# Spreading a cumulated log decay over partitions: DMA from a DRAM scratch in place of selector matmuls

### What is the reference?

```python
f_pre = soft_cap(x @ Wf.T + bf); i_pre = soft_cap(x @ Wi.T + bi)
def step(carry, inp):
    C, n, m = carry
    q_t, k_t, v_t, i_t, f_t = inp
    m_new = jnp.maximum(f_t + m, i_t)
    f_act = jnp.exp(f_t + m - m_new)
    i_act = jnp.exp(i_t - m_new)
    C = f_act[..., None, None] * C + i_act[..., None, None] * (k_t[..., :, None] * v_t[..., None, :])
    n = f_act[..., None] * n + i_act[..., None] * k_t
    qs = q_t * qk_scale
    num = jnp.einsum('bhk,bhkv->bhv', qs, C)
    qn = jnp.einsum('bhk,bhk->bh', qs, n)
    denom = jnp.maximum(jnp.abs(qn), jnp.exp(-m_new)) + 1e-06
    return ((C, n, m_new), num / denom[..., None])
```

### What does the change do?

The selector matmuls, their inputs, the split copies of d and the PSUM tile d_bc are removed. The queue of SyncE writes d (8 x 256) to a scratch tensor in DRAM and reads it back as four broadcasts to 32 partitions each (for the query decay) and one broadcast to 128 partitions (8 KB on each, 1 MB in all). VectorE adds the mask to four heads and both chunks in one operation, and the column term, which was part of that operation, goes in as the bias of ScalarE's exponential, now one for each head and chunk. The exponential of the query decay reads the loaded tile instead of PSUM and stands later in ScalarE's order. On VectorE the low part of the turned input stands ahead of the query decay in the prologue.

```diff
+        d_wide = sb("d_wide", [P, H, TOK])
+        d_scratch = nc.dram_tensor("cell_d_scratch", [H, TOK], F32, kind="Internal").ap()
-        d_bc = psum("d_bc", [P, HG, TOK])
+        xt_bank = [psum(f"xt_bank{i}", [P, 512]) for i in range(2)]
...
         @block.sync
+            def spread_d(n):
+                sp.wait_ge(S["chain"], n.count(CHAIN, D_SUMMED))
+                sp.dma_start(d_scratch, d_sum[:, :]).then_inc(S["d_written"], 16)
+                sp.wait_ge(S["d_written"], n.count(16, 16))
+                for j in range(HG):
+                    sp.dma_start(e_d[j * DK:(j + 1) * DK, n.parity],
+                                 d_scratch.rearrange("(g j) t -> j g t", j=HG)[j].partition_broadcast(DK)).then_inc(S["e_d_loaded"], 16)
+                sp.dma_start(d_wide[:, :, :].rearrange("p h t -> p (h t)"), d_scratch.rearrange("h t -> (h t)").partition_broadcast(P))\
+                    .then_inc(S["d_wide_loaded"], 16)
             def step(n, res, ln):
+                if res:
+                    spread_d(n + 1)
                 if ln:
                     sp.wait_ge(S["turned"], (n + 1).count(2, 2))
                     load_ln(n + 3)
...
         @block.scalar
             def e_d_evac(n):
-                act.wait_ge(S["exp_d_mm"], n.count(1, 1))
-                nc.scalar.activation(e_d[:, n.parity], wb[0][:, :], ACT.Exp).then_inc(S["e_d_done"], 1)
-            def decay_weights(n, g):
-                act.wait_ge(S["e_done"], n.count(4, 2 * g + 2))
-                nc.scalar.activation(wt[:, g], wt[:, g], ACT.Exp).then_inc(S["wt_done"], 1)
+                act.wait_ge(S["e_d_loaded"], n.count(16 * HG, 16 * HG))
+                nc.scalar.activation(e_d[:, n.parity], e_d[:, n.parity], ACT.Exp).then_inc(S["e_d_done"], 1)
+            def decay_weights(n, c, g):
+                act.wait_ge(S["e_done"], n.count(2, g + 1))
+                act.wait_ge(S["cols_done"], n.count(1, 1))
+                for j in range(HG):
+                    r = g * HG + j
+                    last = nc.scalar.activation(wt[:, g, j, c], wt[:, g, j, c], ACT.Exp, bias=cols[:, n.parity, c, r:r + 1])
+                last.then_inc(S["wt_done"], 1)
             def step(n, ahead, ln_ahead):
-                decay_weights(n, 0)
+                decay_weights(n, 0, 0)
                 if ahead:
                     q_evac(n + 1)
                     q_round(n + 1)
-                decay_weights(n, 1)
+                decay_weights(n, 0, 1)
                 if ahead:
                     k_evac(n + 1)
+                for g in range(G):
+                    decay_weights(n, 1, g)
                 if ahead:
                     v_evac(n + 1, 0)
                     og_evac(n + 1, 0)
                     e_cols(n + 1)
                     og_finish(n + 1, 0)
-                    e_d_evac(n + 1)
                     q_spread(n + 1)
                     v_evac(n + 1, 1)
+                    e_d_evac(n + 1)
                     q_spread_low(n + 1, (0, 1))
...
         @block.vector (gate_chain)
+                dve.wait_ge(S["d_written"], n.count(16))
                 for c in range(2):
                     t = slice(c * C, (c + 1) * C)
                     link(nc.vector.tensor_tensor_scan(d_sum[:, t], log_f[:, t], zeros[:, :], 0.0, ALU.add, ALU.add))
...
-                link(nc.vector.tensor_copy(d_split[0:H, n.parity], d_sum[:, :]))
-                link(nc.vector.tensor_tensor(d_split[32:32 + H, n.parity], d_sum[:, :], as_f32(d_split[0:H, n.parity]), ALU.subtract))
             def exponents(n, g):
-                dve.wait_ge(S["d_bc_done"], n.count(2, g + 1))
-                dve.wait_ge(S["cols_done"], n.count(1, 1))
-                for c in range(2):
-                    for j in range(HG):
-                        r = g * HG + j
-                        last = nc.vector.scalar_tensor_tensor(wt[:, g, c, j * C:(j + 1) * C], d_bc[:, j, c * C:(c + 1) * C],
-                                                              cols[:, n.parity, c, r:r + 1], mask[:, :], ALU.add, ALU.min)
-                    last.then_inc(S["e_done"], 1)
+                dve.wait_ge(S["d_wide_loaded"], n.count(16, 16))
+                nc.vector.tensor_tensor(wt[:, g].rearrange("p j c t -> p (j c) t"),
+                                        d_wide[:, g * HG:(g + 1) * HG].rearrange("p j (c t) -> p (j c) t", c=2),
+                                        mask[:, :].unsqueeze(1).broadcast_to([P, 2 * HG, C]), ALU.add).then_inc(S["e_done"], 1)
...
         @block.tensor
-            def spread_d(n):
-                pe.wait_ge(S["k_w_done"], n.count(2, 2))
-                for g in range(G):
-                    last = nc.tensor.matmul(wb[0][:, g * TOK:(g + 1) * TOK], sel_part[:, g * P:(g + 1) * P],
-                                            d_split[:, n.parity], start=True, stop=True)
-                last.then_inc(S["exp_d_mm"], 1)
-            def broadcast_d(n, g):
-                pe.wait_ge(S["e_done"], n.count(4, 2 * g))
-                for j in range(HG):
-                    r = g * HG + j
-                    last = nc.tensor.matmul(d_bc[:, j], sel_head[:, r * P:(r + 1) * P], d_split[:, n.parity], start=True, stop=True)
-                last.then_inc(S["d_bc_done"], 1)
             def step(n, ahead, ln_ahead):
-                broadcast_d(n, 0)
-                if ahead:
                     if n.offset:
                         pe.wait_ge(S["y_done"], n.count(2, -1))
                     q_proj(f)
-                broadcast_d(n, 1)
                 pe.wait_ge(S["og_tanh_done"], n.count(2, 2))
                 scores(n, 0, 0)
...
                     v_proj(f, 1)
-                    spread_d(f)
                 numerator(n, 1)
                 state_product(n, 1)
                 if ahead:
-                    pe.wait_ge(S["e_d_done"], f.count(1, 1))
+                    pe.wait_ge(S["k_w_done"], f.count(2, 2))
                 turn_h(n, 0)
```

More of the change, by code:

```diff
@@ L532, in mlstm_phase @@
     ROWS = 72
+    assert HG * G == H
     QK_SCALE = float(DK) ** -0.5
@@ L552, in mlstm_phase @@
         ogw, ogb = sb("ogw", [P, 2, D]), sb("ogb", [P, 2, D])
-        wt = sb("wt", [P, G, 2, HG * C])
+        wt = sb("wt", [P, G, HG, 2, C])
         a = sb("a", [P, G, HG * C])
[L556 to L560, removed]
+        d_wide = sb("d_wide", [P, H, TOK])
+        d_scratch = nc.dram_tensor("cell_d_scratch", [H, TOK], F32, kind="Internal").ap()
         x_ln = this.x[:, :, :].rearrange("p (u c) d -> p u c d", u=2)
@@ L579, in mlstm_phase @@
         rows = sb("rows", [96, TOK])
-        d_split = sb("d_split", [GATES, 2, TOK], F32R)
         cols = sb("cols", [P, 2, 2, ROWS])
@@ L599, in mlstm_phase @@
         new_part = slice(HG * DV1, HG * DV1 + DV1)
[L601 to L607, removed]
+        names = """made stats_raw stats_done veps_done rstd_done xn_done turned xt_hi_done xt_lo_done
+            gates_done tanh_done chain keep_m_done rows_turned cols_done e_cols_done d_written d_wide_loaded e_d_loaded e_d_done
             q_mm q_done q_hi_done q_lo_done k_mm k_done k_hi_done k_lo_done v_mm v_done og_mm og_tanh_done og_done ogw_done kt_mm k_w_done q_d_done
-            d_bc_done e_done wt_done s_done a_done n_done den_step h_done c_done keep_c_done keep_c_turned bd_done
+            e_done wt_done s_done a_done n_done den_step h_done c_done keep_c_done keep_c_turned bd_done
             h_stats_raw h_stats_done h_veps_done h_rstd_done h_norm_done h_scaled_done ho_done
@@ L613, in mlstm_phase @@
         ln_loaded = [sem("ln_loaded0"), sem("ln_loaded1")]
-        CHAIN = 14
-        MADE = 9
+        CHAIN = 12
+        D_SUMMED = 8
+        MADE = 8
         OUT_PARTS = range(staging.first_of("out"), staging.behind("out"))
@@ L654, in step @@
                     load_res(n + 1)
-            sp.dma_start(raw_sel_head[:, :], weights["sel_head_source"]).then_inc(S["sel_loaded"], 16)
-            sp.dma_start(raw_sel_part[:, :], weights["sel_part_source"]).then_inc(S["sel_loaded"], 16)
             sp.wait_ge(*stored_before)
@@ L661, in _ @@
             load_ln(At(0, 2))
+            spread_d(At(0, 0))
             with sp.Fori(0, NS // 2 - 2) as pair:
@@ L677, in _ @@
             nc.gpsimd.memset(rows[:, :], 0.0).then_inc(S["made"], 1)
-            nc.gpsimd.memset(as_f32(d_split[:, :, :]), 0.0).then_inc(S["made"], 1)
             nc.gpsimd.memset(zeros[:, :], 0.0).then_inc(S["made"], 1)
@@ L733, in _ @@
         def _(act):
[L734 to L737, removed]
             def turn(n, first=False):
@@ L743, in turn @@
                     act.wait_ge(S["turned"], n.count(2, b + 1))
-                    nc.scalar.activation(xt_hi[:, 2 * b:2 * b + 2], xt_bank(b), ACT.Copy).then_inc(S["xt_hi_done"], 1)
+                    nc.scalar.activation(xt_hi[:, 2 * b:2 * b + 2], xt_bank[b][:, :], ACT.Copy).then_inc(S["xt_hi_done"], 1)
             def gate_tanh(n):
@@ L815, in front @@
                 gate_tanh(n)
-                selectors()
                 q_evac(n)
```

(30 more changed lines are left out.)

### Where does the old version spend its time?

One profiled execution on the slowest core, in us unless ns is written; L12 is line 12 of the kernel. 1 busy time (PEld: TensorE's weight loads), 2 busy tenths in 40 slices (PEclk: granted clock), 3 DMA queues, 4 the chain that ended last, 5 costly groups with the idle time before them and its releaser, 6 DMA issues. The chain is left out here.

```text
span 2244.9 us, 37148 instructions
## 1 busy us (share of the span) xinstructions
PE 2171.0 (97%) x12288; PEld 1795.9 (80%) x12288; DVE 1727.7 (77%) x3735; ACT 1280.8 (57%) x2189; POOL 566.7 (25%) x658
## 2 busy tenths in 40 slices
PE   6999999989999999999999999999998799999998
PEld 4888888868888888888888888888886688888886
DVE  7777777776887878888887878787877677777775
ACT  5877777775444343444343444444443577777776
POOL 3222221222223232323232323222222222221120
PEclk9999999999999999999999999999998899999999
DMA  4211111231101011010101010101011111111111
GB/s 149 90 75 70 62 74 65 75 108 38 57 29 52 32 39 45 28 56 28 56 28 56 28 56 28 56 28 56 28 53 56 66 76 75 75 57 74 56 56 56
DMA packets 41842, 128.69 MB, mean 57 GB/s; under 512 B 3476, under 2 KB 3788, under 8 KB 33860
## 3 DMA queue, kind: packets, MB, share of 16 engines
q1 hardware_dynamic: 36292, 118.25, 14.8%
q10 hardware_dynamic: 5328, 9.52, 1.3%
q0 software_dynamic: 176, 0.34, 0.0%
HBM read 77.76 MB, written 50.33 MB: 57 GB/s over the span
## 5 line engine op out<-in xcount | busy, mean ns | idle before, releaser
L396 DVE TENSOR_TENSOR ffn_h_lo<-ffn_hb,ffn_h_hi 128x512 fp32r<-128x512 f32 x512 | 353.0, 690 | 149.8 <-ACT ffn_h_hi L316 143.7
L312 ACT ACTIVATE ffn_hb<-ffn_hb,w_b 128x512 f32<-128x512 f32 x512 | 339.0, 662 | 85.3 <-PE ffn_hb L431 69.7
L316 ACT ACTIVATE ffn_h_hi<-ffn_hb 128x512 fp32r<-128x512 f32 x512 | 306.2, 598 | 16.2
L977 DVE SCALAR_TENSOR_TENSOR cell_wt<-cell_d_bc,cell_cols,w_mask 128x128 f32<-128x128 f32 x512 | 138.2, 344 | 47.6 <-PE cell_d_bc L1218 46.6
L806 ACT ACTIVATE cell_wt<-cell_wt 128x1024 f32<-128x1024 f32 x64 | 67.9, 1061 | 187.2 <-DVE cell_wt L977 187.2
L702 POOL TENSOR_TENSOR cell_state_bd<-cell_state,w_head_mask 128x260 f32<-128x260 f32 x128 | 89.8, 722 | 288.1 <-DVE cell_state L1010 284.6
L1145 PE MATMUL cell_wb<-vo_hi,cell_xt_hi 128*128 128x512 f32 x384 | 156.1, 407 | 0.3 <-ACT cell_og L789 0.3
L1146 PE MATMUL cell_wb<-vo_hi,cell_xt_lo 128*128 128x512 f32 x384 | 150.9, 393 | 0.0
L1147 PE MATMUL cell_wb<-vo_lo,cell_xt_hi 128*128 128x512 f32 x384 | 150.6, 392 | 0.0
L1145 PE MATMUL cell_wb<-cell_xt_hi,qk_hi 128*128 128x256 f32 x512 | 146.4, 286 | 0.0
L276 POOL TENSOR_TENSOR ffn_xb<-x_first,w_b_half 128x512 f32<-128x512 f32 x64 | 86.7, 1385 | 233.4 <-DVE out_buffer L363 224.6
(11 more groups left out here) (209 smaller groups left out, 6244.8 us busy)
## 6 DMA issues: line engine op xcount, KB each, us to landing
x_after_ffn<-out_buffer SPq DMA_DIRECT2D x16, 1024.0 KB, 3.9
x_first<-x_after_ffn SPq DMA_DIRECT2D x32, 512.0 KB, 5.3
out_buffer<-x_after_ffn SPq DMA_DIRECT2D x32, 512.0 KB, 4.7
x_after_cell<-out_buffer SPq DMA_DIRECT2D x32, 512.0 KB, 3.3
out_x<-out_buffer SPq DMA_DIRECT2D x16, 1024.0 KB, 3.9
ffn_x_odd<-in_x SPq DMA_DIRECT2D x8, 1024.0 KB, 4.8
ffn_x_odd<-x_after_cell SPq DMA_DIRECT2D x8, 1024.0 KB, 4.8
x_first<-in_x SPq DMA_DIRECT2D x7, 1024.0 KB, 4.8
```

The lines of the kernel that those rows point to most:

```text
L312: nc.scalar.activation(bank[:, :], bank[:, :], ACT.Gelu_apprx_tanh, bias=b1[:, j:j + 1]).then_inc(gelu_done, 1)
L316: nc.scalar.activation(h_hi[:, j % RING], bank[:, :], ACT.Copy).then_inc(h_hi_done, 1)
L396: nc.vector.tensor_tensor(h_lo[:, j % RING], h_bank[j % RING][:, :], as_f32(h_hi[:, j % RING]), ALU.subtract)\
L977: last = nc.vector.scalar_tensor_tensor(wt[:, g, c, j * C:(j + 1) * C], d_bc[:, j, c * C:(c + 1) * C], cols[:, n.parity, c, r:r + 1], mask ...
```

### What were the times without the change?

| what | value |
|---|---|
| median of 3 runs | 2249.78 us (2247.81 to 2249.95) |
| the profiled execution's own time | 2246.74 us |
| its span | 2244.9 us |
| granted TensorE clock, mean | 0.992 |
| TensorE busy | 2171.0 us (97%) |
| VectorE busy | 1727.7 us (77%) |
| ScalarE busy | 1280.8 us (57%) |
| GpSimd busy | 566.7 us (25%) |
| exponential of the decay weights, 128x1024, x64 | 67.9 us, 1061 ns each |
| DMA of 512 KB into the cell's x, issue to landing | 5.3 us |
| DMA of 80 KB of gate weights, issue to landing | 1.8 us |
| DMA bytes in all | 128.69 MB, mean 57 GB/s |

### What did the forecast say?

TensorE was taken to limit the cell stage; removing 1.93 us a step over 32 steps saves 62 us, 2249.8 - 62 = 2188 us, perhaps a few microseconds given back. Predicted 2190 us, range 2175 to 2214 us.

### What happened to the run time?

The kernel now needs 2.2% less time.

| kernel | median us | runs from ... to | ratio to before, 95% interval |
|---|---|---|---|
| before | 2249.86 | 2247.81 to 2253.12 (4 runs) | |
| after | 2201.87 | 2198.09 to 2202.81 (4 runs) | 0.9777 [0.9765, 0.9789] |

The change takes 48.0 us off, 1.50 us for each of the 32 steps. The forecast was 2190 us, in a range of 2175 to 2214 us. The profiled execution took 2198.09 us, its span is 2196.3 us, and its mean granted clock is 0.991 (0.992 before).

What follows compares the result with a forecast made beforehand.

Steps and rivals of the forecast that it cites:

- 0.75, 0.75 and 0.43 us: TensorE's cell stage: time lost to two groups of four spreading matmuls and two query-decay matmuls, 1.93 us a step together.
- step length of 37.4 us: Cell stage: one step of 256 tokens takes about 37.4 us, with TensorE's matmuls following almost without a pause.
- a few microseconds of it perhaps given back to waits for VectorE: TensorE's path: a few microseconds of the 62 us gain might be lost again to waits for VectorE.
- VectorE's relief: VectorE's exponents: sixteen operations of 0.27 us become two of about 1.3 us, two split copies go; about 2.4 us gained.
- the late eight of the short exponentials: ScalarE before the value evacuation: short exponentials cost about 1.5 us more, hidden in 2.4 us of idle time.
- The DMA way: SyncE's queue: d ready at 1042.3 us, read back near 1050; query decay wanted near 1052, 1 MB spread at 1067.
- The outcome on the other side: Write, wait and four reads take over 15 us in one queue, holding up ScalarE: 2280 us; chance of slower 0.06.

### Why was the prediction right, and which term was mis-sized?

The prediction was a gain of about 60 us (2190 us); 48.0 us were measured (2201.87), inside its range. Its cause was the right one, but two of its sizes were off, and it was helped by luck in that the errors partly cancel: the matmuls were worth about 5 us more than priced, and what was given back about 19 us in place of a few.

**Main cause: ten matmuls a step left TensorE's stream.** The prediction priced them at 0.75, 0.75 and 0.43 us, 62 us in 32 steps, by the gaps that they left between their neighbours. With ten matmuls of their shape put back at their old places, and all else as changed, the kernel took 2251.94 us, so 50.1 us came back. With the collision of the next paragraph taken out of both kernels, the change is worth 2243.39 - 2176.48 = 66.9 us. The term was read rightly, slightly too low, because a group also held up its neighbour: around the two matmuls for the query decay the neighbours stood 0.76 us apart before and 0.23 after, so 0.53 us left where 0.43 were priced. (The step length of 37.4 us that the prediction names enters no term; in the trace it is 38.04 us.)

**The mis-sized term: "a few microseconds of it perhaps given back to waits for VectorE".** It was 14 us against the 62 forecast, 18.9 against the 66.9 that the change is worth without the collision, and of another kind than a plain wait. VectorE adds a constant to a 128x8 denominator just after it has set GpSimd off on a multiplication of 1.28 us, and while GpSimd runs, this addition does not end. Before the change VectorE waited 0.79 us for the numerator at this point, and so met only the end of GpSimd's operation (mean 252 ns). With the matmuls ahead of the numerator gone, the numerator was there in time, the wait vanished, and the addition lasted until GpSimd was done (0.96 us in the second chunk of a step, mean 566 ns). That took 20.1 us more of VectorE (36.2 - 16.1), which now sets the pace of the second half of the step (from the second value product to the second output product; 15.94 us, and 15.14 without the collision). With the addition in a form that takes the maximum with a tile in PSUM too, it lasted 162 ns, and the changed kernel took 2176.48 us, 25.4 less; the same edit took 5.5 us off the kernel before, so TensorE was not quite free of VectorE there either. The difference, 19.9 us, or 18.9 as the difference of the two gains of 66.9 and 48.0 us, is what this collision cost the change. The Trainium skill, in "SBUF — State Buffer", section "Who interferes with whom", says that an operation of a tensor with a constant can run in a mode that uses VectorE's second pair of SBUF ports, which is also GpSimd's only one, and that whoever comes second stands until the other's instruction is over. The traces agree: the addition ended within 0.03 us of GpSimd's multiplication, whether it began 0.34 us into it (after the change), 0.63 us (after the change, with VectorE's normalisation of the next input moved earlier) or 1.05 us (before the change). That the ports are the reason is the page's; the runs show the form of the instruction and GpSimd's operation as the condition.

**VectorE's relief: there, and no gain.** The prediction had VectorE gain about 2.4 us a step and did not count it in its sum. The sixteen exponent operations of a step became two, 4.3 to 2.4 us (2.6 were forecast). They stand in the first half of the step, where VectorE waits for scores anyway. With the old sixteen operations on the DMA-loaded tile, and ScalarE's two long exponentials with them, the kernel took 2198.23 us, 3.6 less than with the new form. With the new form alone on the kernel before, still fed by matmuls, it took 2254.21 us, 3.4 more than before.

**ScalarE: hidden, but twice as dear as forecast.** The prediction put the late eight of the short exponentials into an idle time of ScalarE ahead of the value evacuation. The short exponentials cost 2.9 us a step more (159.8 against 67.9 us), not 1.5. Eight of them fit ahead of the value evacuation, which starts 2.95 us after the start of the value product in both kernels. The Trainium skill, in "ScalarE: Activation LUTs", section "What ACT_TABLE_LOAD costs", has about 280 ns and 0.833 ns a column for an activation whose bias is a column, and 186 ns of fixed part with constants. That would be an estimated 387 ns for 128 columns; the trace has 392, so it agrees.

**The DMA way: early enough.** The prediction had the query decay landed near 7.7 us after d, against the 10 us until it was wanted. The trace has about 5 us (1.3 for write and wait, 1.7 for four issues, 2.0 for landing), and ScalarE takes it up without a wait, 3.8 us later. The 1 MB broadcast lands in 4.6 us and lies ready for 17 us. The outcome on the other side, a chain of over 15 us, was far off. The 42 MB more that the DMA engines move were not seen to delay the loads of x, which land in 5.4 us against 5.3.

What stays open: how much VectorE still holds TensorE up once the collision is gone. Between 700 and 1600 us the gates' matmuls then wait 0.2 us for VectorE, but their weight loads still 7.9 us. Moving 1.0 us a step of VectorE's other work out of the second half took 9.9 us off the changed kernel (2191.98 us), but it was not tried together with the other form of the addition. The 3 to 4 us that the regrouping seems to cost in both kernels were not explained.

### What carries over to other kernels?

A matmul that only copies rows to partitions costs its place in TensorE's stream (here 0.66 us for four). Where TensorE has no idle time, a DMA through DRAM can take over, if it has several microseconds to land; here it cost nothing that was seen. Price such a removal by the gap between its neighbours, and then ask which engine sets the pace of each half of the step when TensorE is faster: a wait that vanishes can put an instruction on top of another engine's. Compare the mean duration of every small instruction before and after; one that grew without a change in its shape names the collision, and another form of it, with one operand in PSUM, may avoid it.

### What did the runs show of the hardware that was not expected?

- An operation of a 128x8 tile in SBUF with a constant lasted between 171 and 1143 ns in one kernel. In the changed kernel 31 of its 64 calls began while a GpSimd operation of 128x512 ran, and all 31 ended 0.02 to 0.04 us after it; the other 33 took 0.17 us. The same sum as an operation of an SBUF tile, a constant and a PSUM tile took 162 ns at the same place.
- The multiplication of two 128x512 tiles in SBUF did not stand still beside GpSimd, but slowed: 0.69 us alone, 0.99 us beside GpSimd's expansion of the state. GpSimd slowed too: its two operations took 1.85 us there, where the median of one is 0.62 us. Timelines of VectorE and GpSimd in the changed kernel:

```profile
1030.27 0.69 DVE L1035 TENSOR_TENSOR cell_h<-cell_h,cell_ogw 128x512 f32<-128x512 f32 x1
...
1036.95 0.99 DVE L1035 TENSOR_TENSOR cell_h<-cell_h,cell_ogw 128x512 f32<-128x512 f32 x1
```

```profile
1036.57 1.85 POOL L705 TENSOR_TENSOR cell_state_bd<-cell_state,w_head_mask 128x260 f32<-128x260 f32 x2 [0.24 <-DVE cell_state L1018]
```

- Four matmuls of 40 rows and 256 columns with other operands, whose results nobody reads, cost the same 0.66 us up to the next matmul as the selectors they stood for.
